# Queries of a cross-attention layer by seven half-block products, and the last group's remainder taken before the scaling

### What is the reference?

```python
x = _rmsnorm(hidden_states, ln_weight)
h_q = (x @ w_q.T).reshape(b, lq, H, DH)                 # H = 32, DH = 128, D = 512
h_k = (key_value_states @ w_k.T).reshape(b, lk, H, DH)
h_v = (key_value_states @ w_v.T).reshape(b, lk, H, DH)
score = jnp.einsum('bqhd,bkhd->bhqk', h_q, h_k) + position_bias[None]
score = jnp.where(m, score, -jnp.inf)
score = jax.nn.softmax(score, axis=-1)
score = jnp.where(m, score, 0.0)
attn = jnp.einsum('bhqk,bkhd->bqhd', score, h_v).reshape(b, lq, H * DH)
out = attn @ w_out.T
return hidden_states + out
```

### Which lines change?

After the first group the queries too are made by seven products of half blocks, two heads by two halves of the tokens to a round, in 14 rounds of four quarters each. A quarter has two of these products (the fourth of each round has one): one between the scores and the value products, one between the values and the output. Their results go through memory (`ques`). The eight query tiles of the first group are made at full length in a row before the first quarter. The last group makes no queries; in it the head's remainder (`low_half`) comes before the scaling, and VectorE takes the copy of the values. GpSimd makes the sums of half weights and, once, of the half tokens; the value weights of the next group are split by ScalarE (hi) and GpSimd (lo) and not by VectorE. The adapter's weights are loaded in the last group, into other buffers. Waits and loads that follow from this are left out below where nothing more hangs on them.

```diff
+Q_STEP = [("A11", "A12"), ("S2", "S3"), ("A22", "S1"), ("S4", None)]
+Q_SLOT = {"A11": 0, "A12": 1, "S2": 2, "S3": 3, "A22": 0, "S1": 1, "S4": 2}
+Q_OLD = {"A11": ("A22", 1), "A12": ("S1", 1), "S2": ("S4", 1), "S3": ("S3", 1), "A22": ("A11", 0), "S1": ("A12", 0),
+         "S4": ("S2", 0)}
+Q_TAKEN = {"A12": "c1", "S2": "C11", "S3": "u2", "A22": "u3", "S1": "C21", "S4": "u4"}
+QP = XH // 2 - 2
...
+def step(g, q):
+
+    return 2 * g + (q - 1) // GROUP, Q_STEP[(q - 1) % GROUP]
+
+
+def next_halves(g, q):
+
+    r, names = step(g, q + 1) if q < 8 else (2 * g + 2, Q_STEP[0])
+    return (r, names) if not isinstance(r, int) or r < QP else (r, ())
...
+        qts = [qt, pt[:, 1, :]]
+        q_w = r_a[:, 2048:4096].rearrange("p (w s c) -> p w s c", w=4, s=2)
+        tx = {"T1": r_a[:, 4096:6144], "T2": t3[:, :], "T3": r_a[:, 0:2048], "T4": r_a[:, 6144:8192]}
+        tx = {m: t.rearrange("p (s k t) -> p s k t", s=2, k=2) for m, t in tx.items()}
...
-        aws = sb("aws", [P, KT, P + E])
-        bws = sb("bws", [P, D])
+        qw = sb("qw", [P, 2, D])
+        aws = sraw[:, :, :].rearrange("p w c -> p (w c)")[:, 0:KT * (P + E)].rearrange("p (k c) -> p k c", k=KT)
+        bws = qw[:, 0, :]
...
+                    m, ahead = {2: ("C11", 0), 3: ("C21", 0), 4: ("C12", -1), 5: ("C22", -1), 6: ("C12", 0),
+                                7: ("C22", 0), 8: ("C11", 1), 9: ("C21", 1)}[q + 1]
+                    sp.wait_ge(q_st[m], 32 * g + 16 * ahead)
+                sp.dma_start(qts[(q + 1) % 2][:, :], tile_at(ques, 8 * g + q + 1))\
+                    .then_inc(qt_ld[(q + 1) % 2], 16)
...
+            def query_store(m, r, p):
+
+                sp.wait_ge(q_dv, 7 * r + KEY_SUMS[m])
+                sp.dma_start(tile_at(ques, p + GROUP * (int(m[2]) - 1) + int(m[1]) - 1), q_out[m]).then_inc(q_st[m], 16)
+
+            def query_weights(g, u, after):
+
+                sp.wait_ge(qw_lo, after)
+                sp.dma_start(qw[:, u % 2, :], xq[bass.ds(GROUP * g + GROUP + u, 1), :, :].rearrange("a p c -> (a p) c"))\
+                    .then_inc(qw_ld[u % 2], 16)
+
+            def group(g, last=False):
+                first = isinstance(g, int) and g == 0
+                before = isinstance(g, int) and g == GROUPS - 2
+                for q in range(1, 7 if last else 9):
                     next_key(g, q)
...
+            def query_sums(r):
+
+                first = isinstance(r, int) and r == 0
+                for u in range(2):
+                    pool.wait_ge(qw_ld[u], 16 * r + 16)
+                if first:
+                    pool.wait_ge(kw_lo, 7 * KP)
+                else:
+                    pool.wait_ge(qw_lo, 7 * (r - 1) + KEY_HALF["S1"] + 1)
+                nc.gpsimd.tensor_tensor(q_raw("S1"), q_raw("A21"), q_raw("A22"), ALU.add).then_inc(qs_raw, 1)
+                pool.wait_ge(qs_raw, 4 * r + 1)
+                nc.gpsimd.tensor_tensor(q_raw("S2"), q_raw("S1"), q_raw("A11"), ALU.subtract).then_inc(qs_raw, 1)
+                nc.gpsimd.tensor_tensor(q_raw("S3"), q_raw("A11"), q_raw("A21"), ALU.subtract).then_inc(qs_raw, 1)
+                pool.wait_ge(qs_raw, 4 * r + 2)
+                if not first:
+                    pool.wait_ge(qw_lo, 7 * (r - 1) + KEY_HALF["S4"] + 1)
+                nc.gpsimd.tensor_tensor(q_raw("S4"), q_raw("A12"), q_raw("S2"), ALU.subtract).then_inc(qs_raw, 1)
+
...
+            def token_sums(kt):
+
+                t1, t2, t4 = tx_raw["T1"], tx_raw["T2"], tx_raw["T4"]
+                n = 7 * kt
+
+                def put(dst, a, b, op):
+                    nc.gpsimd.tensor_tensor(dst, a, b, op).then_inc(tx_raw_rdy, 1)
+
+                if kt:
+                    pool.wait_ge(tx_lo, 1)
...
+            def value_weights(g):
+
+                for h in range(GROUP):
+                    pos = LOOPED + h
+                    pool.wait_ge(w_hi, PER_LOOP * g + pos + 1)
+                    nc.gpsimd.tensor_tensor(w_r["v"][:, 1, h, :], ring[:, slot_of(pos), :],
+                                            w_r["v"][:, 0, h, :].bitcast(F32), ALU.subtract).then_inc(w_lo, 1)
 
...
+                if q == GROUP and making:
+                    value_halves(g, c)
+                if not (isinstance(c, int) and c == 0):
+                    probabilities(c)
+                if making and q and step(g, q)[1][0] == "A11":
+                    query_first(step(g, q)[0])
                 if back:
                     head_hi_out(c - 1)
-                if isinstance(c, int) and c == 1:
-                    first_quarters_split(*FIRST_SPLITS[c])
-                queries(c + 1)
+                if making:
+                    r, names = next_halves(g, q)
+                    for name in names:
+                        if name:
...
+            def query_sum(name, r):
+
+                def put(m, dst, a, with_=None):
+                    if with_:
+                        dve.wait_ge(q_dv, 7 * r + KEY_SUMS[with_])
+                    nc.vector.tensor_tensor(dst, a, J0[:, :], ALU.add).then_inc(q_dv, 1)
+
+                dve.wait_ge(q_mm, 7 * r + KEY_HALF[name] + 1)
+                first = isinstance(r, int) and r == 0
+                if name == "A12":
+                    dve.wait_ge(q_c1, r + 1)
+                    if first:
+                        dve.wait_ge(xq_st[2], 32)
+                    else:
+                        dve.wait_ge(q_st["C21"], 16 * r)
+                    put("C11", q_z, q_x)
+                elif name == "S2":
+                    put("u2", q_x, q_x)
+                elif name == "S3":
+                    if first:
+                        dve.wait_ge(xq_st[1], 32)
+                    else:
+                        dve.wait_ge(q_st["C22"], 16 * r)
+                    put("u3", q_y, q_x, "u2")
+                elif name == "A22":
+                    dve.wait_ge(q_st["C11"], 16 * r + 16)
+                    put("C21", q_z, q_y, "u3")
+                elif name == "S1":
+                    put("C22", q_y, q_y)
+                    put("u4", q_x, q_x)
+                elif name == "S4":
+                    put("C12", q_x, q_x, "u4")
+
+            def quarter(g, q, back, front, adds=None):
+                c = 8 * g + q
+                end = isinstance(g, int) and g == GROUPS - 1
+                making = q and not end
...
+                    if making and step(g, q)[1][0] != "A11":
+                        query_sum(step(g, q)[1][0], step(g, q)[0])
                     dve.wait_ge(xs_exp, 4 * c + 4)
                     nc.vector.reciprocal(rinv[:, 0:HB], sums[:, 0, 0:HB]).then_inc(xs_rcp, 1)
                     dve.wait_ge(xs_rcp, 2 * c + 1)
                     nc.vector.tensor_tensor(rinv[:, 0:HB], rinv[:, 0:HB], anyv[:, HB * n:HB * n + HB], ALU.mult)\
                         .then_inc(xs_rcp, 1)
+                    if back and end:
+                        low_half(c)
                     dve.wait_ge(xs_rcp, 2 * c + 2)
                     nc.vector.tensor_tensor(scb, scb, rinv[:, 0:HB].unsqueeze(2).broadcast_to((P, HB, P)), ALU.mult)\
                         .then_inc(xs_norm, 1)
                 turn = front and not (isinstance(c, int) and c >= END)
+                if back and (q == GROUP and not end or end and not front):
+                    low_half(c)
                 if turn:
                     turn_blocks(c)
-                if back and not (isinstance(c, int) and c == 1):
+                if back and q != GROUP and not end:
                     low_half(c)
                 if turn:
                     own_blocks()
-                if isinstance(c, int) and c == 1:
-                    group_rest(*FIRST_SPLITS[c])
+                if turn and end:
+                    dve.wait_ge(xv_mm, c + 5)
+                    dve.wait_ge(xv_sb, c + 4)
+                    nc.vector.tensor_copy(vals[:, (q // GROUP + 1) % 2, q % GROUP, :], J1[:, :]).then_inc(xv_sb, 1)
 
             def low_half(c):
...
+            def quarter_end(g, q):
+
+                if isinstance(g, int) and g == GROUPS - 1:
+                    return
+                r, names = next_halves(g, q)
+                for name in names:
+                    if name:
+                        query_lo(name, r)
+                if q and step(g, q)[1][1]:
+                    query_sum(step(g, q)[1][1], step(g, q)[0])
 
...
+            def first_queries(d):
+                h, n = d % GROUP, d // GROUP
+                if n == 0:
+                    pe.wait_ge(w_lo, G0 + SLOT["q"][h] + 1)
+                if d > 1:
+                    pe.wait_ge(xq_sb, d - 1)
+                queries(bank[d % 2], h, n)
+
+            def query_product(name, r):
+
+
+                pe.wait_ge(qw_lo, 7 * r + KEY_HALF[name] + 1)
+                if name == "A11":
+                    if not isinstance(r, int) or r:
+                        pe.wait_ge(q_dv, 7 * r)
+                elif name == "A12":
+                    pe.wait_ge(q_c1, r + 1)
+                else:
```

(96 more changed lines are left out.)

305 lines of the change are left out of this document (219 added, 86 removed).

### What does the profiler show before the change?

The page is one execution under the profiler, slowest core; times in us unless marked ns, Lnnn a source line. Parts: engine busy times, 40 slices in busy tenths (PEclk is TensorE's granted clock), DMA queues, the critical chain, the costliest instruction groups (busy, mean ns, idle before and its releaser), DMA issues.

```text
span 1003.1 us, 17423 instructions
## 1 busy us (share of the span) xinstructions
PE 988.7 (99%) x5340; PEld 828.2 (83%) x5340; DVE 681.6 (68%) x2136; ACT 598.2 (60%) x1925; POOL 248.4 (25%) x268
## 2 busy tenths in 40 slices
PE   8999998999999999999999999999999999999998
PEld 7877776788888888888888888888888888888885
DVE  7337788798888658566666765755765856766465
ACT  3127767534344386676766676767676767676542
POOL 2606624665556301010101110111101010101000
PEclk9999999999999999999999999999999999999999
DMA  8201101354444333122222211321321221221002
GB/s 269 64 22 43 54 11 44 119 196 169 158 169 156 137 127 100 49 74 67 82 63 75 71 53 45 110 65 42 101 67 52 89 70 50 85 62 32 22 12 84
DMA packets 52594, 84.17 MB, mean 84 GB/s; under 512 B 7232, under 2 KB 14400, under 8 KB 52544
## 3 DMA queue, kind: packets, MB, share of 16 engines
q1 hardware_dynamic: 49680, 82.33, 25.8%
q10 hardware_dynamic: 2864, 1.22, 0.5%
HBM read 64.65 MB, written 18.87 MB: 83 GB/s over the span
## 4 chain that ended last, share of the span: by engine, by line
PE 92%; DVE 2%; ACT 2%; DMA 1%; issue 1%; POOL 1%; SPq 0%; POOLq 0%; DVEq 0%; ACTq 0%
PE bank L1417 25%; PE bank L1418 24%; PE bank L1419 24%; PE bank L1661 5%; PE bank L1679 5%; PE bank L1511 2%; PE bank L1550 2%; PE bank L1520 1%; PE bank L1744 1%; ACT pt L846 1%; PE bank L1760 1%; DMA sc<-in_conv_w 1%; DMA ring<-in_ctx_t 1%; PE bank L1425 1%; ACT sc L813 0%
## 5 line engine op out<-in xcount | busy, mean ns | idle before, releaser
L846 ACT COPY pt<-blocks 32x128 f32<-32x128 f32 x720 | 213.6, 297 | 15.3 <-DVE blocks L1270 6.3
L457 POOL TENSOR_TENSOR bm<-maskb,pb 128x512 f32<-128x512 bf16 x64 | 75.4, 1178 | 548.8 <-DVE nmx L1234 548.8
L813 ACT ACTIVATE sc<-sc,nmx 128x128 f32<-128x128 f32 x256 | 99.8, 391 | 113.9 <-DVE nmx L1234 113.8
L1234 DVE CUSTOM_DVE_ANT_0 sc<-bank,bm 128x128 f32<-128x128 f32 x256 | 58.9, 286 | 79.0 <-issue 77.7
L1417 PE MATMUL bank<-r_x,r_a 128*128 128x512 f32 x256 | 105.1, 411 | 0.0
L1417 PE MATMUL bank<-r_q,r_o 128*128 128x512 f32 x256 | 100.4, 392 | 0.5 <-DVE r_o L1263 0.5
L1418 PE MATMUL bank<-r_x,r_a 128*128 128x512 f32 x256 | 100.0, 390 | 0.0
L1419 PE MATMUL bank<-r_x,r_a 128*128 128x512 f32 x256 | 99.9, 390 | 0.0
L1417 PE MATMUL bank<-r_q,r_c 128*128 128x512 f32 x256 | 99.8, 390 | 0.0
L1419 PE MATMUL bank<-r_q,r_o 128*128 128x512 f32 x256 | 99.7, 389 | 0.0
L1418 PE MATMUL bank<-r_q,r_o 128*128 128x512 f32 x256 | 99.6, 389 | 0.0
(11 more groups left out here) (243 smaller groups left out, 2303.1 us busy)
## 6 DMA issues: line engine op xcount, KB each, us to landing
ring<-in_xv SPq DMA_DIRECT2D x32, 256.0 KB, 2.6
ring<-in_xk SPq DMA_DIRECT2D x32, 256.0 KB, 2.9
kt<-keys SPq DMA_DIRECT2D x32, 256.0 KB, 2.6
ring<-in_xq SPq DMA_DIRECT2D x32, 256.0 KB, 3.8
ring<-in_xo SPq DMA_DIRECT2D x32, 256.0 KB, 3.7
kt_b<-keys SPq DMA_DIRECT2D x32, 256.0 KB, 2.7
ring<-in_ctx_t SPq DMA_DIRECT2D x16, 256.0 KB, 2.7
keys<-sc SPq DMA_DIRECT2D x16, 256.0 KB, 2.0
```

The source lines that it names most:

```text
L457: nc.gpsimd.tensor_tensor(bm[:, q % 2, :, :], maskb[:, HB * n:HB * n + HB, :], pb[:, h, :].unsqueeze(1).broadcast_to((P, HB, P)), ALU.add)\
L813: nc.scalar.activation(t, t, ACT.Exp, scale=-1.0, bias=nmx[:, 0, b:b + 1], accum_out=sums[:, 0, b:b + 1]).then_inc(xs_exp, 1)
L846: ins = nc.scalar.copy(pt_b[j * SQ:(j + 1) * SQ, :, i * SQ:(i + 1) * SQ], turned_in[i * SQ:(i + 1) * SQ, j, :, :])
L1234: nc.vector.tensor_tensor_reduce(scb[:, b, :], SX[:, b * P:(b + 1) * P], bm[:, q % 2, b, :], -1.0, BIG, ALU.add, ALU.min, nmx[:, 0, b:b + ...
```

### How long did it take before?

| | |
|---|---|
| time, median of three | 1005.9 us |
| the profiled execution's own time | 1005.54 us |
| its span | 1003.1 us |
| TensorE busy, matmuls | 988.7 us (99%), 5340 |
| VectorE, ScalarE, GpSimd busy | 681.6 us (68%), 598.2 us (60%), 248.4 us (25%) |
| share of TensorE in the chain that ended last | 92% |
| granted TensorE clock | 1.00 in all stretches |
| 400 to 900 us: TensorE, VectorE, ScalarE, GpSimd busy | 500.0, 329.5, 345.6, 58.8 us |
| one quarter from 604.29 us: scaling, remainder on VectorE | 0.69 us, 0.65 us |
| query copy, head copy on ScalarE in it | 0.59 us, 0.58 us |

### What was expected?

It took TensorE, never idle between 400 and 900 us, as the bound: 1005.9 - 19.0 + 2.5 + 3 + 1.5 + 2 + 1 = 996.9 us, taken as 996 because small terms may partly hide, range 989 to 1001.

### Did it help?

The edit hardly moved the run time (+0.38%).

The changed kernel takes 1009.77 us (median of eight, 1006.39 to 1012.12) against 1005.51 us before (1004.76 to 1006.47): a ratio of 1.0038, 95% interval 1.0023 to 1.0053. It is slower, by 4.3 us.

What follows compares the result with a forecast made beforehand.

Steps and rivals of the forecast that it cites:

- The work removed: 14 query rounds in the loop cost 42 products instead of 48: 84 fewer at 0.2267 us, 19.0 us off the path.
- The rival: Loop: busier ScalarE delivers block moves late, 0.4 us in each of 56 quarters (22 us), 1010 us; chance of slower 0.06.
- the other 10 us of the forecast: Losses added back across the kernel: 2.5 us loop, 3 last group, 1.5 end, 2 attention start, 1 elsewhere.
- The start: Start of attention: GpSimd's 14 token-sum steps of some 1.3 us fit beside seven query tiles (19 us), just in time; 2 us lost.
- The loop: Loop: value weights split by ScalarE then GpSimd, the fourth a few tenths late; 2.5 us lost over seven groups.
- The last group and the end: Last group: chain outlasts TensorE's 7.2 us, 3 us lost over three quarters; end, where 24 products hid waits, loses 1.5 us.
- The cycle of about 8.1 us: Last-group quarters: exponentials, head copy, remainder, scaling, block turn and moves form this cycle, against 7.2 us of TensorE.

Runs made afterwards that it cites:

- the start, the loop and the moves all lightened: Changed kernel without 9 of 12 block moves in three last-group quarters, token sums and loop value-weight splits on 32 of 512 columns: 996.84 us, ratio to before 0.9914.

### Why was the prediction wrong?

It forecast 996 us, faster by 9.9 us; the kernel takes 1009.8 us, slower by 4.3. The main cause: TensorE has 84 products less, worth 19.0 us, but waits for VectorE, ScalarE and GpSimd in places where the products used to cover them. In the span 23.8 us are given back, where the forecast put 10, and the largest part, 10.7 us, lies at the start of the attention, in the sums of token quarters that the new products need. With 6 in place of 14 of these sums on GpSimd and 2 in place of 6 on VectorE the kernel took 1001.4 us, 8.4 less, and was faster than before (ratio 0.9965, 0.9951 to 0.998).

Point by point; the attention runs in 64 quarters (one head, one half of the tokens), numbered from 0:

- **The work removed** was right: 84 products of 0.2267 us, 5256 matmuls against 5340, and loop quarters with two half-block products take 9.97 us, those with one 8.61 or 9.31.
- **The rival**, block moves 0.4 us late in each quarter of the loop, did not happen. ScalarE and VectorE are busier, yet the long quarters are as long as before (9.97 and 9.96 us). Its 1010 us is 1005.9 - 19.0 + 22, without the other 10 us of the forecast; that the measured time falls on it is luck.
- **The start**, put at 2 us, gave back 10.7. This is the step that failed: "GpSimd makes the token sums in 14 steps of some 1.3 us beside seven query tiles in a row (19 us), just in time". The steps took 1.6 us on average, 1.29 where VectorE had nothing large to do and 1.6 to 1.8 beside it, and VectorE's own took 1.66 to 1.78 instead of 0.69 beside them; four sums of half weights (4.4 us) stood between, so that the last token sum ended at 376.0 us and not near 367.7, where the seven query tiles ended. The larger omission: the forecast followed data and not program order. VectorE does all the remainders of these sums before the maxima of quarter 1, which it takes at 380.06 though the scores stood there at 371.5. TensorE waited 4.85 us, and quarter 1 took 17.06 us; with the fewer sums it took 10.04. The order of the half weights alone is not it: with them put ahead of the last token sums the kernel took 1008.8 us, and 4.8 us of waiting turned up at the copy of the values. What is left with the fewer sums, 2.2 us, goes with a second wait of 2.5 us, which the forecast did not have: a result of VectorE stands behind a remainder that waits for ScalarE, and ScalarE makes its twelve block moves first. No run took this wait away.
- **The loop**, put at 2.5 us for late value weights, gave back 4.7: the fourth quarter of each group takes 9.31 us and not 8.61, six times 0.7 us. The value weights were nearly in time: GpSimd ended the fourth at 649.93 us and its product started at 649.99, and ScalarE's part of the split made the exponentials 0.13 us late. The cost is in VectorE's scaling, which takes 1.75 us beside GpSimd's splits (in all three such quarters that were read) and 0.69 without them; the head's remainder comes behind it, and TensorE waits for that (0.28 us in the quarter that was read). With these splits on 32 of 512 columns, and the two other parts lightened, the scaling took 1.19 us and the quarter 8.82; with either of the other two alone the quarter stayed at 9.30 to 9.35.
- **The last group and the end**, put at 3 + 1.5 us, gave back 8.4: 6.0 us of waits, 1.6 us of half clock, the rest smaller. The cycle of about 8.1 us was near (8.61, 7.92 and 7.82 measured); the steps that have a time in the profile before leave some 1.8 us of it for the exponentials, which took 1.65 from 951.43 us. What the forecast passed over is the tail: VectorE adds four output tiles between the end of the head's products and the maxima of the next quarter, and now nothing of TensorE's covers it; a wait of 2.0 us follows. With 9 of 12 block moves left out in three quarters the waits for them (2.0 us) vanished and 0.8 came back at the remainder. The new place of the remainder is a gain: put back behind the scaling, the kernel took 1014.2 us.
- **The clock** was not in the forecast at all. Before, it is at 2.4 GHz throughout the attention; after, three stretches of 3.4 to 6.8 us at 1.2 GHz stand in or right behind waits of 2 to 5 us. Of the 13.7 us at half clock in the profiled execution (mean 0.993 over 1007.9 us) the 6.8 around the longest wait cost nothing, since VectorE set the time there: with the wait filled by twenty other products and the clock up, that quarter took 17.12 us, without 17.06. The other two cost 1.4 us (quarter 2 took 14.06 us with it and 12.71 without, at the same wait) and 1.6 us (quarter 61, 11.18 and 9.60), and whether the clock falls there differs from run to run. The Trainium skill, "TensorE: Matmul & The Clock Gate", section "Part 1: The HAM clock gate", says that the gate knows two states and follows how busy the engine has lately been; the granted clock of 0.50 and 1.00 around these waits agrees.

That GpSimd and VectorE stretch each other here is in line with the Trainium skill, "SBUF — State Buffer", section "Who interferes with whom", which says that a VectorE instruction with two inputs in SBUF contends with a GpSimd instruction that reads SBUF. The trace agrees: VectorE's sums and remainders of two SBUF tiles of 128x512 took 1.52 to 1.78 us from 366.4 to 375 us, while GpSimd made its own, and 0.68 and 0.69 us at 377.5 and 385.7, when it was idle.

Left open: with the start, the loop and the moves all lightened the kernel took 996.8 us, and the end still gave back 8.1 us. Of these 1.5 us are half clock in quarter 61, and 1.5 us a last output store that landed later than in the changed kernel (3.9 against 2.5 us behind VectorE's last addition); why it did is open. No run took away the tail's wait for the remainder, so that part of the account rests on the trace alone. Nor did any run shorten GpSimd's sums without VectorE's, or ScalarE's split without GpSimd's; what each engine's part is worth is read from the trace.

### What carries over to other kernels?

When an engine that bounds the kernel gets less work, look up each place where that work covered another engine's chain, above all the one-time preparation and the tail, and walk the other engines' programs there in their order, since an in-order engine delays urgent work behind what merely stands ahead of it. Take the durations for such a walk from a stretch where the same engines work at the same time: the scaling took 0.69 us in most quarters and 1.75 in those where GpSimd had been given more to do.

### What did the runs show of the hardware?

- A sum of two SBUF tiles of 128x512 took VectorE 1.66 to 1.78 us beside GpSimd's sums and 0.69 us alone; GpSimd's took 1.6 to 1.8 us beside such instructions of VectorE, and 1.29 us for one step during which VectorE had none.
- In the loop VectorE's scaling of 128x512 took 1.75 us beside GpSimd's splits of the value weights, and 0.69 us in the quarters without them.
- The changed kernel scatters much more than the one before: 1006.39 to 1012.12 us against 1004.76 to 1006.47. The mean granted clock of an execution goes with it: 0.998 at 1006.39 and 1007.22 us, 0.993 at 1011.65 and 1012.12.
- A half-clock stretch cost time only where TensorE set the time. The 6.8 us of it at the longest wait changed nothing (17.06 us with it, 17.12 without), 3.4 us of it in quarter 61 cost 1.6 us.
- With 38% more traffic over the span (116 in place of 84 GB/s in the mean), 16 MB of queries written and read back, no wait of TensorE named a transfer behind 345 us.
- The last output store landed 2.5 us behind VectorE's last addition in the profiled execution of the changed kernel, 4.2 us behind it in that of the kernel with fewer token sums, and 3.9 us in that with all three parts lightened.
